# A two-layer kernel on one core: half of attention's value blocks moved from GpSimd to DMA

## The chip, the cores and the metric

The kernel runs on one core of a Trainium2 chip. The metric is the device time of one execution in microseconds (us). The median of three runs of the kernel before is 1261.54 us (1259.09 to 1262.31). One more execution was taken by the profiler; it ran 1256.79 us, and its span from the first to the last instruction is 1255.0 us. The engines are TensorE (PE), VectorE (DVE), ScalarE (ACT), GpSimd (POOL) and SyncE (SP); SP computes nothing here and issues DMAs.

## The reference, cut to what matters

Two layers work on 4 x 1024 tokens of 256 values. Layer 0 has a gated recurrence and a second recurrent block. Layer 1 has a differential attention and a mixture of experts. The change sits in layer 1's attention:

```python
q = (x @ Wq.T).reshape(b, n, H, D, 2).transpose(0, 1, 4, 2, 3).reshape(b, n, 2 * H, D) * scale
k = (x @ Wk.T).reshape(b, n, H, D, 2).transpose(0, 1, 4, 2, 3).reshape(b, n, 2 * H, D)
v = (x @ Wv.T).reshape(b, n, H, 2 * D).transpose(0, 2, 1, 3)
att = jnp.einsum('bnqd,bnkd->bnqk', q, k)
att = jax.nn.softmax(att.astype(jnp.float32), axis=-1)
att6 = att.reshape(b, n, 2, H, 2, H)
att2 = att6[:, :, 0, :, 0, :] - lam * att6[:, :, 1, :, 1, :]
out = jnp.einsum('bnah,bhnd->bnad', att2, v)
```

Each token attends over its own heads: for every token there is a 32 x 32 matrix of products of heads (H = 16 heads, two kinds, D = 8), a softmax over its rows, the difference of two 16 x 16 quarters, and a product with that token's 16 x 16 values. So attention is thousands of small independent products, one per token.

## The kernel before, in words

The tokens are worked on in two halves of 2048 tokens (h = 0 and 1). For each half `attention` runs and then `mlp`. Inside `attention` every engine has its own program, and semaphores order them. After the projections and transposes come 16 rounds (GB = 16), each over 128 tokens. What a round i does, engine by engine:

- SP spreads keys: `spread_k(i, s)` (L1251, issued at L1255) copies round i's keys in 4 DMAs of 32 partitions x 1 KB into the zeroed block-diagonal room `Kbd` (`l_k_room` in the trace). There are two buffers s; round i's copy waits until the scores of round i - 2 are done.
- PE computes `scores(i)` (L1501) as soon as the keys have landed and DVE has emptied the bank of scores. Then follow `combine` of an earlier round (L1514, the difference of the two kinds), `turn_o` (L1523, a transpose of the output) and `weigh` (L1535, attention times values). In step j of PE's loop stand scores(j+1), combine(j-2), turn_o(j-3), weigh(j-2).
- DVE does `clamp` (L1647), `lower` (L1654), two reductions to the row's bound (L1656, L1660), and then the previous round's `sums` (L1667 and the reciprocal L1669).
- POOL does `below_top` (L1302, the bound minus the scores), `normalize` of the previous round (L1310, times the reciprocal), and `spread_v` (L1319).
- ACT does `take_att` (a copy), `take_o` (a copy), `exponent` (L1371 and L1373), `take_pv` (a copy) and its own `spread_v` (L1380). The copies all carry the line of a helper, L1353.

The values need a block-diagonal room too, `Vbd` (`l_v_room`): for 8 groups G of 16 partitions each, the columns of block G hold the values of that group's rows and zero elsewhere. ACT writes blocks 0 to 3 (BY_ACT = 4) with a scale that is 1 or 0 per partition. POOL writes blocks 4 to 7 with one product with `maskV`, 128 partitions x 1024 elements, zeros included. Two buffers s alternate, so `spread_v(i)` waits for `weigh(i - 2)`.

Around the rounds stand POOL's memsets: L1289 clears `Kbd` early (`blank`), L1297 clears `attT` right before the rounds (`padded`).

Of the kernel before, what the change touches and what calls it, by code (L numbers as in the profile page):

```python
# [12 lines left out]
ALU = mybir.AluOpType  # L13
# [3 lines left out]
P = 128  # L17
# [5 lines left out]
TH = B * TJ  # L23
# [47 lines left out]
class Core:  # L71
# [13 lines left out]
    def sem(self, name):  # L85
        s = self.nc.alloc_semaphore(name)
        self.sems.append(s)
        return s
# [961 lines left out]
H_, D_, DV = 16, 8, 16  # L1050
NH = 2 * H_
GB = 16
G8 = P // GB
# [72 lines left out]
def attention(c, h, own):  # L1126
# [5 lines left out]

    nc = c.nc
    c.phase = f"at{h}_"
    AREA, BY_ACT = TH * DM, 4
    H1, area0 = c.HB[h], c.HB[1 - h].rearrange("p t n -> p (t n)")
    area1 = c.sb("area1", [P, 2 * AREA], ctx=own)
# [5 lines left out]
    VT = area1[:, AREA:].rearrange("p (g t d) -> p g t d", g=GB, t=TH)  # L1143
# [15 lines left out]
    xhat = area2[:, 0:TJ * DM].rearrange("p (t n) -> p t n", t=TJ)  # L1159
    Kbd = c.k_room[:].rearrange("p (s t g n) -> p s t g n", s=2, t=4, g=G8)  # L1160
    Vbd = c.v_room[:].rearrange("p s (t n) -> p s t n", t=TH)
    T = c.t_room[:].rearrange("p (s r n) -> p s r n", s=3, n=NH)
    top = c.sb("top", [P, 4 * G8, 2], ctx=own)
    mx = c.sb("mx", [P, 2, 4 * G8], ctx=own)
# [10 lines left out]
    QK0, HD0, V0, VT0, O0, F0, JOBS = 0, 16, 32, 40, 48, 56, 72  # L1175
# [6 lines left out]

        return sum(1 for m in range(n + 1) if by_act[m] == by_act[n])

    sem = lambda n: c.shared("attn_" + n)
    stats_ready, rstd_ready = sem("stats_ready"), sem("rstd_ready")
    xn_ready, h1_ready, xhat_ready = sem("xn_ready"), sem("h1_ready"), sem("xhat_ready")
    bias_added = sem("bias_added")
# [2 lines left out]
    blank = sem("blank")  # L1191
    bounded = sem("bounded")
    k_spread, vbd_ready = [sem(f"k_spread{s}") for s in range(2)], sem("vbd_ready")
    vbd_rest = sem("vbd_rest")
    s_ready, s_free, t_ready, e_ready, rz_ready = sem("s_ready"), sem("s_free"), sem("t_ready"), sem("e_ready"), sem("rz_ready")
    clamped, top_ready, mx_ready, summed = sem("clamped"), sem("top_ready"), sem("mx_ready"), sem("summed")
    norm_ready, cp_ready = sem("norm_ready"), sem("cp_ready")
    att_ready, pv_ready, o_ready = sem("att_ready"), sem("pv_ready"), sem("o_ready")
# [7 lines left out]
    def emptied_by(n, hh):  # L1206

        return (empty_a, hh * ACTS + emptied(n)) if by_act[n] else (empty_d, hh * DVES + emptied(n))

    def emptied_wait(eng, n, hh):  # L1210
        eng.wait_ge(*emptied_by(n, hh))

    def upto(i):

        return h * GB + i + 1
# [7 lines left out]
    with nc.Block() as block:  # L1223
# [25 lines left out]
        @block.sync  # L1249
        def _(sp):  # L1250

            def spread_k(i, s):

                for t in range(4):
                    sp.dma_start(Kbd[t::4, s, t], KT[t::4, i * G8:(i + 1) * G8, :]).then_inc(k_spread[s], 16)  # L1255

            sp.wait_ge(blank, h + 1)
            emptied_wait(sp, V0 - 2, h)
            emptied_wait(sp, V0 - 1, h)
            for i in range(2):  # L1260
                spread_k(i, i)
            for i in range(2, GB):
                sp.wait_ge(s_ready, upto(i - 2))
                spread_k(i, i % 2)
            sp.wait_ge(s_ready, upto(GB - 1))
            sp.dma_start(c.w1_in, c.d["w1"].rearrange("(k p) n -> p k n", p=P)).then_inc(w1_loaded, 16)
            sp.wait_ge(norm_ready, upto(GB - 1))
            sp.dma_start(c.w2_in, c.d["w2"].rearrange("(k p) n -> p k n", p=P)).then_inc(w2_loaded, 16)
            sp.dma_start(c.b2, c.d["rows"][ROW["b2_attn"]:ROW["b2_attn"] + 1, :].broadcast_to([P, DM])).then_inc(w2_loaded, 16)
            sp.wait_ge(w1_loaded, h * 16 + 16)  # L1270
            sp.wait_ge(w2_loaded, h * 32 + 32)

        @block.gpsimd
        def _(pool):
            order = Steps(pool, pool_order, h * (9 - 2 * EARLY))

            def rstd(n):
                kind, b = LN[n]
                pool.wait_ge(stats_ready, counted(n))
                order.then(pool.tensor_scalar(ve[:, kind], mv[:, kind, :, 1], EPS, None, ALU.add))  # L1280
                pool.tensor_tensor(rs[:, kind], ve[:, kind], c.mhalf[:, 0:TJ], ALU.pow).then_inc(rstd_ready, 1)

            for n in range(2 * EARLY, 8):
                rstd(n)


            pool.wait_ge(xhat_ready, h * B + B)
            order.did(pool.memset(top[:], FMAX))
            pool.memset(Kbd, 0.0).then_inc(blank, 1)  # L1289
            for b in range(B):  # L1290
                part = H1[:, b * TJ:(b + 1) * TJ, :]
                pool.tensor_tensor(part, part, c.bo1[:].unsqueeze(1).broadcast_to([P, TJ, DM]),
                                   ALU.add).then_inc(bias_added, 1)

            pool.wait_ge(empty_a, h * ACTS + emptied(O0 - 2))
            pool.wait_ge(empty_d, h * DVES + emptied(O0 - 1))
            pool.memset(attT, 0.0).then_inc(padded, 1)  # L1297

            def below_top(i):

                pool.wait_ge(mx_ready, upto(i))
                pool.tensor_tensor(T[:, i % 3], mx[:, i % 2].unsqueeze(2).broadcast_to([P, 4 * G8, NH]), T[:, i % 3],  # L1302
                                   ALU.subtract).then_inc(t_ready, 1)

            def normalize(i):

                pool.wait_ge(rz_ready, upto(i))
                if i >= 2:
                    pool.wait_ge(cp_ready, upto(i - 2))
                pool.tensor_tensor(PN[:, i % 2].rearrange("p k n a -> p n k a"),  # L1310
                                   T[:, i % 3].rearrange("p n (k a) -> p n k a", k=2),
                                   Z[:, i % 2].unsqueeze(2).unsqueeze(3).broadcast_to([P, 4 * G8, 2, H_]),
                                   ALU.mult).then_inc(norm_ready, 1)

            def spread_v(i, s):

                if i >= 2:
                    pool.wait_ge(pv_ready, upto(i - 2))
                pool.tensor_tensor(Vbd[:, s].rearrange("p t (G d) -> p t G d", d=DV)[:, :, BY_ACT:, :],  # L1319
                                   VT[:, i, :, :].unsqueeze(2).broadcast_to([P, TH, G8 - BY_ACT, DV]),  # L1320
                                   c.maskV[:, BY_ACT:].unsqueeze(1).unsqueeze(3).broadcast_to([P, TH, G8 - BY_ACT, DV]),
                                   ALU.mult).then_inc(vbd_rest, 1)

            spread_v(0, 0)
            spread_v(1, 1)
            for i in range(GB + 1):
                if i < GB:
                    below_top(i)
                if i:
                    normalize(i - 1)  # L1330
                if 2 <= i < GB:
                    spread_v(i, i % 2)

            for b in range(2):
                pool.wait_ge(ff_stats_ready, h * 2 + b + 1)
                if b:
                    pool.wait_ge(ff_rstd_ready, h * 2 + b)
                pool.tensor_scalar(c.ff_ve[:], c.ff_mv[:, b, :, 1], EPS, None, ALU.add).then_inc(ff_order, 1)
                pool.wait_ge(ff_order, h * 2 + b + 1)
                pool.tensor_tensor(c.ff_rs[:, b], c.ff_ve[:], c.mhalf[:, 0:TJ], ALU.pow).then_inc(ff_rstd_ready, 1)  # L1340

        @block.scalar
        def _(act):
# [25 lines left out]
            def exponent(i):  # L1369
                act.wait_ge(t_ready, upto(i))  # L1370
                act.activation(T[:, i % 3], T[:, i % 3], ACT.Relu).then_inc(bounded, 1)  # L1371
                act.wait_ge(bounded, upto(i))
                act.activation(T[:, i % 3], T[:, i % 3], ACT.Exp, scale=-1.0).then_inc(e_ready, 1)  # L1373

# [67 lines left out]
        def _(pe):  # L1442
# [5 lines left out]
            for b in range(B):  # L1448
# [8 lines left out]
                for t in range(TJ):  # L1457
                    n = QK0 + b * TJ + t
# [13 lines left out]
            for n in range(V0, VT0):  # L1472
                u, G = (n - V0) // 4, 2 * ((n - V0) % 4)
# [52 lines left out]
            def weigh(i, s):  # L1526

                pe.wait_ge(vbd_ready, upto(i))
                pe.wait_ge(vbd_rest, upto(i))
                pe.wait_ge(att_ready, upto(i))  # L1530
                if i >= 2:
                    pe.wait_ge(o_ready, upto(i - 2))
                for t in range(TH):
                    r, j = t // 4, t % 4
                    last = pe.matmul(PV[s][NH * j:NH * (j + 1), r * P:(r + 1) * P], attT[:, s, t, :], Vbd[:, s, t, :],  # L1535
                                     start=True, stop=True)
                last.then_inc(pv_ready, 1)
# [20 lines left out]
            for u in range(2):  # L1558
                pe.wait_ge(ok_ready, h * 2 + u + 1)
                for n in F[u]:  # L1560
                    k, G = (n - F0) // 2 % 2, 4 * ((n - F0) % 2)
# [6 lines left out]
                for n in PR[u]:  # L1568
                    bank_free(n)
                    for q in range(2):  # L1570
                        t = 8 * u + 2 * (n - PR[u][0]) + q
# [7 lines left out]
        def _(dve):  # L1579
# [61 lines left out]
            def clamp(i):  # L1641

                dve.wait_ge(s_ready, upto(i))
                if i >= 3:
                    dve.wait_ge(norm_ready, upto(i - 3))
                flat = T[:, i % 3].rearrange("p (r g) n -> p r (g n)", r=4)
                dve.tensor_scalar(flat, SC, 0.0, -FMAX, ALU.min, ALU.max).then_inc(clamped, 1)  # L1647

            def lower(i):

                t = T[:, i % 3]
                flat = t.rearrange("p (r g) n -> p r (g n)", r=4)
# [935 lines left out]
```

## Time and profile before

| What | us | Share of the span |
|---|---|---|
| Median of 3 runs | 1261.54 | |
| The profiled execution | 1256.79 | |
| Its span | 1255.0 | |
| PE busy | 1048.6 | 84% |
| DVE busy | 808.9 | 64% |
| ACT busy | 671.9 | 54% |
| POOL busy | 367.8 | 29% |

Busy shares are averages over very different stages. The 16 rounds of the first half's attention fill the stretch from about 464 to 562 us, those of the second half from about 776 to 874 us. In these two stretches the shares are unlike the table's, so the stage has to be read alone. "Idle before" in a row is the engine's own idle time just ahead of the instruction, with what ended it. A DMA's row on SP (SPq) shows how long SP was held to issue it, not how long the bytes took.

### The profile page before, as it was taken

The numbers are of one execution on the slowest core, as the hardware profiler recorded it, in microseconds if no ns is written. First come the engines' busy times: TensorE is split into PE (matmuls) and PEld (weight loads), VectorE is DVE, ScalarE is ACT, GpSimd is POOL, SyncE is SP. The second block draws the span as 40 slices with busy tenths as digits, with TensorE's granted clock in tenths as the row PEclk, the third lists the DMA queues.
The fourth block names the chain that finished last, engine by engine and source line by source line (L and its number), as shares of the span: only waits on it lengthen the run. The fifth ranks groups of instructions, "written<-read, shape, count | busy, mean of one in ns | idle before, by whom it ended". The sixth has DMA issues, their size and how long they took to land. (4 is left out here: it accounts for less than half of the span.)

```text
span 1255.0 us, 24346 instructions
## 1 busy us (share of the span) xinstructions
PE 1048.6 (84%) x9622; PEld 908.2 (72%) x9623; DVE 808.9 (64%) x1508; ACT 671.9 (54%) x1097; POOL 367.8 (29%) x307
## 2 busy tenths in 40 slices
PE   6979998998995887776899788776689979399996
PEld 5667887997994476665799547655579869299996
DVE  6795673658878059966766615996676465545554
ACT  6573642534423556884554354788455456355553
POOL 1000001100210318980110132898012021145553
PEclk9988998999997997998999899799799975599998
DMA  8050002000000000010000000002000049434441
GB/s 290 1 142 1 1 1 105 1 1 1 1 2 1 1 14 28 28 56 24 1 17 18 17 0 16 26 28 67 12 18 18 17 151 357 135 127 141 133 141 43
DMA packets 45658, 68.42 MB, mean 55 GB/s; under 512 B 5793, under 2 KB 37298, under 8 KB 45428
## 3 DMA queue, kind: packets, MB, share of 16 engines
q1 hardware_dynamic: 39224, 45.39, 11.0%
q0 software_dynamic: 4992, 19.54, 5.1%
q10 hardware_dynamic: 1344, 2.11, 0.5%
q8 instruction: 70, 1.15, 0.4%
q14 instruction: 28, 0.23, 0.1%
HBM read 46.02 MB, written 17.73 MB: 51 GB/s over the span
## 5 line engine op out<-in xcount | busy, mean ns | idle before, releaser
L1353 ACT COPY at_area<-at_work 128x512 f32<-128x512 f32 (+1 forms) x120 | 81.1, 719 | 88.4 <-PE at_work L1461 37.3
L1841 ACT ACTIVATE ml_rT<-ml_f,cols 128x512 fp32r<-128x512 f32 x64 | 44.3, 692 | 86.7 <-PE ml_f L48 86.7
L53 DVE TENSOR_TENSOR ml_rT<-ml_r_in,ml_rT 128x512 fp32r<-128x512 f32 x64 | 44.1, 689 | 66.2 <-ACT ml_r_in L1842 66.0
L2418 PE MATMUL moe_up<-moe_hsT,moe_w_up 128*128 128x128 f32 x624 | 77.3, 278 | 0.0
L2418 PEld LDWEIGHTS moe_up<-moe_hsT,moe_w_up 128*128 128x128 f32 x624 | 74.2, 195 | 0.1
L2432 PE MATMUL moe_dn<-moe_w,moe_aT 128*128 x312 | 73.8, 380 | 0.0
L1501 PE MATMUL at_work<-l_k_room,at_area 32*32 32x128 f32 x2048 | 48.8, 298 | 29.0 <-DVE l_t_room L1654 26.7
L46 PE MATMUL ml_f<-ml_w,ml_rT 128*128 128x256 f32 x256 | 72.7, 284 | 0.0
L48 PE MATMUL ml_f<-ml_w,ml_rT 128*128 128x256 f32 x256 | 72.4, 283 | 0.0
L47 PE MATMUL ml_f<-ml_w,ml_rT 128*128 128x256 f32 x256 | 72.4, 283 | 0.0
L1501 PEld LDWEIGHTS at_work<-l_k_room,at_area 32*32 32x32 f32 x2048 | 39.2, 112 | 38.1 <-issue 34.7
L824 ACT ACTIVATE ffn_G<-ffn_gp,cols 128x256 f32<-128x256 f32 x72 | 30.3, 472 | 66.0 <-PE ffn_gp L48 66.0
L1302 POOL TENSOR_TENSOR l_t_room<-at_mx,l_t_room 128x1024 f32<-128x1024 f32 x32 | 61.3, 1917 | 10.6 <-DVE at_mx L1660 10.6
L46 PE MATMUL ffn_gp<-ffn_hT,ffn_w 128*128 128x256 f32 x192 | 56.2, 293 | 6.7 <-DVE ffn_Y L994 4.4
L1310 POOL TENSOR_TENSOR at_area<-l_t_room,at_Z 128x1024 f32<-128x1024 f32 x32 | 61.4, 1918 | 0.7 <-DVE at_Z L1669 0.7
L1319 POOL TENSOR_TENSOR l_v_room<-at_area,maskV 128x1024 f32<-128x1024 f32 x32 | 60.7, 1898 | 2.9 <-PE at_work L1535 2.9
L2432 PEld LDWEIGHTS moe_dn<-moe_w,moe_aT 128*128 128x128 f32 x312 | 56.3, 190 | 6.3 <-issue 0.3
L2384 POOL DMA_INDIRECT out<-moe_ys,moe_token_out x39 | 39.4, 1010 | 67.5 <-DVE moe_ys L2503 67.5
L46 PE MATMUL ml_f<-ml_hT,ml_w 128*128 128x512 f32 x128 | 52.3, 408 | 7.8 <-DVE ml_hT L53 7.8
L2376 POOL DMA_INDIRECT moe_hs<-row_dram,moe_token_in x39 | 38.2, 979 | 57.9 <-POOLq L2101 46.3
L46 PE MATMUL gru_gp<-gru_hT,gru_wg 128*128 128x512 f32 x128 | 52.6, 411 | 2.9 <-DVE gru_SG L577 2.9
L47 PE MATMUL ffn_gp<-ffn_hT,ffn_w 128*128 128x256 f32 x192 | 54.9, 286 | 0.0
(364 smaller groups left out, 3259.1 us busy)
## 6 DMA issues: line engine op xcount, KB each, us to landing
row_dram<-X SPq DMA_DIRECT2D x16, 512.0 KB, 3.0
moe_w<-in_moe_w SPq DMA_DIRECT2D x16, 512.0 KB, 9.7
l_k_room<-at_area SPq DMA_DIRECT2D x128, 32.0 KB, 1.8
row_dram<-moe_hrow SPq DMA_DIRECT2D x8, 512.0 KB, 7.6
X<-in_x SPq DMA_DIRECT2D x6, 512.0 KB, 9.6
rows<-mod_rows_dram SPq DMA_DIRECT2D x1, 3072.0 KB, 11.4
w_ffn<-in_w_ffn SPq DMA_DIRECT2D x1, 2048.0 KB, 15.8
l_k_room<-in_w SPq DMA_DIRECT2D x2, 1024.0 KB, 5.0
```

Source lines behind the costliest of these rows:

```text
L46: pe.matmul(out, lhs[0], rhs[0], start=start, stop=False)
L47: pe.matmul(out, lhs[0], rhs[1], start=False, stop=False)
L48: return pe.matmul(out, lhs[1], rhs[0], start=False, stop=stop)
L53: return eng.tensor_tensor(low, x, high.bitcast(F32), ALU.subtract)
L1302: pool.tensor_tensor(T[:, i % 3], mx[:, i % 2].unsqueeze(2).broadcast_to([P, 4 * G8, NH]), T[:, i % 3], ALU.subtract).then_inc(t_ready, 1)
L1310: pool.tensor_tensor(PN[:, i % 2].rearrange("p k n a -> p n k a"), T[:, i % 3].rearrange("p n (k a) -> p n k a", k=2), Z[:, i % 2].unsquee ...
L1319: pool.tensor_tensor(Vbd[:, s].rearrange("p t (G d) -> p t G d", d=DV)[:, :, BY_ACT:, :], VT[:, i, :, :].unsqueeze(2).broadcast_to([P, TH, ...
L1353: return act.copy(out, in_)
L1501: last = pe.matmul(SC[NH * j:NH * (j + 1), q, g2 * P:(g2 + 1) * P], QT[rows, i * G8 + g, :], Kbd[rows, s, :, g, :], start=True, stop=True)
L1841: act.activation(rT[:, n % RING, 0, :], f1[:, n % 2, :], ACT.Relu, bias=c.cols[:, col:col + 1])
L2418: last = pe.matmul(up[:, j % 2, m, :], w_up[:, j % 2, k, m * P:(m + 1) * P], hsT[:, j % 2, k, :], start=(k == 0), stop=(k == KD - 1))
L2432: last = pe.matmul(dn[:, j % 2, 0:DM], aT[:, j % 2, m, :], w2[:, bass.ds(e, 1), m, :], start=(m == 0), stop=(m == HM // P - 1))
```

## The change

POOL no longer multiplies the values by a mask. Instead it clears blocks 4 to 7 of both buffers of `Vbd` once per half (a memset of 128 x 2048 elements, `vbd_zero`), and SP copies each group's 16 rows into its own block: 4 DMAs per round, each of 16 partitions x 16 pieces of 16 f32 (64 B a piece). What was zero stays zero, since every round writes the same places. Each buffer has a semaphore of its own, `v_spread[s]`, and PE's `weigh` waits for it in place of `vbd_rest`. ACT's blocks 0 to 3 are as before.

```diff
+            def spread_v(i, s):
+                for G in range(BY_ACT, G8):
+                    rows = slice(GB * G, GB * G + GB)
+                    sp.dma_start(Vbd[rows, s, :, G * DV:(G + 1) * DV], VT[rows, i]).then_inc(v_spread[s], 16)
+
             for i in range(2):
                 spread_k(i, i)
-            for i in range(2, GB):
-                sp.wait_ge(s_ready, upto(i - 2))
-                spread_k(i, i % 2)
+            sp.wait_ge(vbd_zero, h + 1)
+            emptied_wait(sp, O0 - 2, h)
+            emptied_wait(sp, O0 - 1, h)
+            for i in range(2):
+                spread_v(i, i)
+            for i in range(2, GB + 2):
+                if i < GB:
+                    sp.wait_ge(s_ready, upto(i - 2))
+                    spread_k(i, i % 2)
+                if i >= 4:
+                    sp.wait_ge(pv_ready, upto(i - 4))
+                    spread_v(i - 2, i % 2)
...
             pool.memset(attT, 0.0).then_inc(padded, 1)
+            pool.memset(Vbd[:, :, :, BY_ACT * DV:], 0.0).then_inc(vbd_zero, 1)
...
-            def spread_v(i, s):
-
-                if i >= 2:
-                    pool.wait_ge(pv_ready, upto(i - 2))
-                pool.tensor_tensor(Vbd[:, s].rearrange("p t (G d) -> p t G d", d=DV)[:, :, BY_ACT:, :],
-                                   VT[:, i, :, :].unsqueeze(2).broadcast_to([P, TH, G8 - BY_ACT, DV]),
-                                   c.maskV[:, BY_ACT:].unsqueeze(1).unsqueeze(3).broadcast_to([P, TH, G8 - BY_ACT, DV]),
-                                   ALU.mult).then_inc(vbd_rest, 1)
-
-            spread_v(0, 0)
-            spread_v(1, 1)
             for i in range(GB + 1):
                 if i < GB:
                     below_top(i)
                 if i:
                     normalize(i - 1)
-                if 2 <= i < GB:
-                    spread_v(i, i % 2)
...
                 pe.wait_ge(vbd_ready, upto(i))
-                pe.wait_ge(vbd_rest, upto(i))
+                pe.wait_ge(v_spread[s], (h * GB // 2 + i // 2 + 1) * 64)
```

How the queues look, first POOL's program from the first half's rounds on, in the kernel before. `l_v_room` is `Vbd`, `l_t_room` the scores, `at_area` (L1297) `attT` and (L1310) the normalized attention:

```order
63 L1297 MEMSET at_area 128x1024
64 L1319 TENSOR_TENSOR l_v_room<-at_area,maskV 128x16x64 x2
65 L1302 TENSOR_TENSOR l_t_room<-at_mx,l_t_room 128x1024 x2
66 L1310 TENSOR_TENSOR at_area<-l_t_room,at_Z 128x32x2x16
67 L1302 TENSOR_TENSOR l_t_room<-at_mx,l_t_room 128x1024
68 L1310 TENSOR_TENSOR at_area<-l_t_room,at_Z 128x32x2x16
69 L1319 TENSOR_TENSOR l_v_room<-at_area,maskV 128x16x64
```

The same place of the changed kernel (its lines L1319 and L1327 are `below_top` and `normalize`):

```order
63 L1313 MEMSET at_area 128x1024
64 L1314 MEMSET l_v_room 128x32x64
65 L1319 TENSOR_TENSOR l_t_room<-at_mx,l_t_room 128x1024 x2
66 L1327 TENSOR_TENSOR at_area<-l_t_room,at_Z 128x32x2x16
67 L1319 TENSOR_TENSOR l_t_room<-at_mx,l_t_room 128x1024
68 L1327 TENSOR_TENSOR at_area<-l_t_room,at_Z 128x32x2x16
```

Three long instructions a round have become two, and one memset stands ahead of the rounds in place of two products.

SP's program at the start of the first half's attention, in the kernel before (`l_k_room` is `Kbd`):

```order
27 L1255 DMA l_k_room<-at_area 32x256 x64
28 L1266 DMA l_k_room<-in_w 128x2x1024
29 L1268 DMA l_t_room<-in_w 128x8x256
30 L1269 DMA l_t_room<-in_rows 128x256
```

And in the changed kernel:

```order
27 L1257 DMA l_k_room<-at_area 32x256 x8
28 L1265 DMA l_v_room<-at_area 16x16x16 x8
29 L1257 DMA l_k_room<-at_area 32x256 x12
30 L1265 DMA l_v_room<-at_area 16x16x16 x4
31 L1257 DMA l_k_room<-at_area 32x256 x4
32 L1265 DMA l_v_room<-at_area 16x16x16 x4
```

The values of rounds 0 and 1 (8 DMAs) now stand ahead of the keys of round 2. From then on the keys of round i + 1 stand behind the values of round i - 2.

## Rows read from the trace of the kernel before

**Rows 1.** The profile's page, part 5, POOL's three instructions of a round.
```profile
L1302 POOL TENSOR_TENSOR l_t_room<-at_mx,l_t_room 128x1024 f32<-128x1024 f32 x32 | 61.3, 1917 | 10.6 <-DVE at_mx L1660 10.6
L1310 POOL TENSOR_TENSOR at_area<-l_t_room,at_Z 128x1024 f32<-128x1024 f32 x32 | 61.4, 1918 | 0.7 <-DVE at_Z L1669 0.7
L1319 POOL TENSOR_TENSOR l_v_room<-at_area,maskV 128x1024 f32<-128x1024 f32 x32 | 60.7, 1898 | 2.9 <-PE at_work L1535 2.9
```

**Rows 2.** Busy us by stretch: PE, PEld, DVE, ACT, POOL (x instructions), granted clock, DMA share, GB/s.
```profile
464.00:480.00 16.00, 7.02 (x256) 5.68 (x256) 13.81 (x16) 7.53 (x12) 10.78 (x7) 0.67 0.09 27
...
496.11:552.05 55.94, 41.33 (x1281) 33.80 (x1268) 53.33 (x61) 49.85 (x91) 55.94 (x31) 1.00 0.13 41
808.77:864.73 55.96, 40.47 (x1266) 33.25 (x1256) 53.15 (x60) 49.62 (x91) 55.96 (x31) 1.00 0.13 41
```

**Rows 3.** Who waited for whom, 484.9 to 557.6 us: total, times, longest.
```profile
ACT l_t_room L1371 <- POOL l_t_room L1302: 5.8, 10, 0.6
PE at_work L1501 <- DVE l_t_room L1654: 4.1, 10, 0.5
```

**Rows 4.** POOL in order of time: start us, us, what, idle before.
```profile
420.92 1.80 POOL L1289 MEMSET l_k_room<- 128x2048 f32 x1
...
464.34 0.95 POOL L1297 MEMSET at_area<- 128x1024 f32 x1 [32.39 <-DVE at_area L1240]
...
553.91 1.94 POOL L1302 TENSOR_TENSOR l_t_room<-at_mx,l_t_room 128x1024 f32<-128x1024 f32 x1
...
775.92 0.95 POOL L1297 MEMSET at_area<- 128x1024 f32 x1 [32.36 <-DVE at_area L1240]
...
866.58 1.91 POOL L1302 TENSOR_TENSOR l_t_room<-at_mx,l_t_room 128x1024 f32<-128x1024 f32 x1
```

**Rows 5.** DVE in order of time: `clamp` of some rounds, and the last bound.
```profile
475.56 1.16 DVE L1647 TENSOR_SCALAR l_t_room<-at_work 128x1024 f32<-128x1024 f32 x1
...
480.92 1.16 DVE L1647 TENSOR_SCALAR l_t_room<-at_work 128x1024 f32<-128x1024 f32 x1
...
486.88 1.22 DVE L1647 TENSOR_SCALAR l_t_room<-at_work 128x1024 f32<-128x1024 f32 x1 [0.46 <-PE at_work L1501]
...
492.71 1.16 DVE L1647 TENSOR_SCALAR l_t_room<-at_work 128x1024 f32<-128x1024 f32 x1
...
548.38 1.16 DVE L1647 TENSOR_SCALAR l_t_room<-at_work 128x1024 f32<-128x1024 f32 x1
...
552.09 0.22 DVE L1660 TENSOR_REDUCE at_mx<-at_top 128x32 f32<-128x64 f32 x1
...
788.43 1.16 DVE L1647 TENSOR_SCALAR l_t_room<-at_work 128x1024 f32<-128x1024 f32 x1
```

**Rows 6.** PE in order of time: scores (L1501) and weigh (L1535).
```profile
472.63 2.23 PE L1501 MATMUL at_work<-l_k_room,at_area 32*32 32x128 f32 x64 [2.67 <-DVE l_t_room L1654]
...
482.88 1.93 PE L1535 MATMUL at_work<-l_v_room,at_area 128*32 128x128 f32 x32 [0.56 <-ACT at_area L1353]
...
527.03 1.08 PE L1535 MATMUL at_work<-l_v_room,at_area 128*32 128x128 f32 x32 [0.98 <-ACT at_area L1353]
528.56 1.36 PE L1501 MATMUL at_work<-l_k_room,at_area 32*32 32x128 f32 x64 [0.45 <-DVE l_t_room L1654]
```

**Rows 7.** SP in order of time: start us, us SP was held, what, how many.
```profile
0.80 0.43 SPq L281 DMA_DIRECT2D gru_cT<-in_cT  x1
...
502.03 2.42 SPq L1255 DMA_DIRECT2D l_k_room<-at_area  x4
...
1023.31 0.96 SPq L2108 DMA_DIRECT2D moe_w<-in_moe_w  x1
```

**Rows 8.** Line L1255 alone: ns min/median/max of an issue, us to landing.
```profile
L1255 SPq DMA_DIRECT2D l_k_room<-at_area x128: 458/594/1565, 447.1 to 850.1; - x128
...
DMA to landing us min/median/max: 1.7/1.8/2.8
```

**Rows 9.** DMA traffic from 1.9 to 2.35 us.
```profile
DMA packets 381, 0.04 MB, mean 94 GB/s; under 512 B 345, under 2 KB 381, under 8 KB 381
```

More of the change, by code:

```diff
@@ L1134, in attention @@
     c.phase = f"at{h}_"
+    sem = lambda n: c.shared("attn_" + n)
     AREA, BY_ACT = TH * DM, 4
@@ L1161, in attention @@
     Vbd = c.v_room[:].rearrange("p s (t n) -> p s t n", t=TH)
+    vbd_zero = sem("vbd_zero")
+    v_spread = [sem(f"v_spread{s}") for s in range(2)]
     T = c.t_room[:].rearrange("p (s r n) -> p s r n", s=3, n=NH)
@@ L1183, in emptied @@
         return sum(1 for m in range(n + 1) if by_act[m] == by_act[n])
-    sem = lambda n: c.shared("attn_" + n)
     stats_ready, rstd_ready = sem("stats_ready"), sem("rstd_ready")
@@ L1193, in attention @@
     k_spread, vbd_ready = [sem(f"k_spread{s}") for s in range(2)], sem("vbd_ready")
-    vbd_rest = sem("vbd_rest")
     s_ready, s_free, t_ready, e_ready, rz_ready = sem("s_ready"), sem("s_free"), sem("t_ready"), sem("e_ready"), sem("rz_ready")
```

## The prediction, made before the changed kernel ran

> **What bounds the kernel now.** I read the page's groups of instructions first, then the busy time by stretch, and then single rounds in order of time. The page puts POOL at only 29% of the span, but its three products of a round take 1.92, 1.92 and 1.90 us, 32 times each [rows 1]. In the stretches of ten rounds POOL is busy 55.94 of 55.94 us and 55.96 of 55.96 us [rows 2]. So a round lasts 5.59 us and POOL alone sets it. DVE comes second with 53.33 us, or 5.33 a round, ACT with 49.85, PE with 41.33. The waits agree: ACT's exponent waits ten times for POOL's `below_top` [rows 3], and PE's scores wait only some 0.4 us a round for DVE, which is normal handover.
>
> What DVE could do if nothing held it can be seen before POOL has fallen behind: two `clamp`s stand 480.92 - 475.56 = 5.36 us apart [rows 5]. So with POOL out of the way a round can fall from 5.59 to 5.36 us and no further, though a third of POOL's work goes. The most that the change can bring is small.
>
> **The change part by part.**
>
> Removed: 32 products of 1.90 us, 60.7 us of POOL [rows 1]. A round of POOL falls to 1.92 + 1.92 = 3.8 us. DVE then sets the pace. The gain in the steady rounds is 5.59 - 5.36 = 0.23 us each.
>
> Added on POOL: one memset of 128 x 2048 per half. The same shape takes 1.80 us on L1289 [rows 4]. It replaces two products (3.75 us) ahead of round 0, whose `below_top` waits for DVE anyway, so POOL's part is free. But SP now waits for it: blocks are zero at 464.34 + 0.95 + 1.80 = 467.1 us in the first half and at 775.92 + 2.75 = 778.7 in the second [rows 4].
>
> Added on SP: 4 DMAs of 16 KB a round. What does an issue cost? The nearest row is SP's other copy from SBUF to SBUF, the keys: 0.594 us in the median, four in 2.42 us [rows 7, 8]. The low end is the load of `cT`, whose 128 x 2 x 2 pieces of 16 B are more and smaller pieces than one V copy has (256 of 64 B): it held SP for 0.43 us [rows 7]. The high end is the slowest load of this trace that was neither waiting for data nor the first: 0.96 us for 512 KB [rows 7]; the keys themselves once took 1.57 [rows 8]. I take 0.60, the keys' value, since source, target and queue are the same. Do the 64 B pieces hold up the DMA engines? While `cT` was loaded they passed 345 packets under 512 B in 0.45 us [rows 9]. That is 0.45 x 16 / 345 = 21 ns for one packet on one engine, so 256 pieces take 256 x 21 / 16 = 0.33 us, less than the issue.
>
> The row for the keys, of which one piece is 1 KB, shows landing 1.8 us after the issue [rows 8]. The Trainium skill, page "DMA: Bandwidth & Descriptors", section Specifications, asks for at least 512 B per transfer for full rate and says that below it the engine reads, modifies and writes; by that rule the 64 B pieces would cost more than their bytes. The small packets of rows 9 went through at 21 ns each, so the trace does not bear out a cost that matters here; what the rule would do is my second case.
>
> Eight issues a round are 8 x 0.6 = 4.85 us of SP with the gaps, under 5.36. So SP keeps up, at 90% of its time. It is also a chain: the values of round i - 2 wait for weigh(i - 4), and the keys of round i + 1 are queued behind them on SP. PE's scores wait for those keys, and everything else for the scores. From the end of that weigh: 0.1 + 2.4 (values) + 1.8 (start of the keys' fourth issue) + 1.8 (landing) = 6.1 us. Scores(i + 1) start two rounds later, minus the way from scores to the end of weigh. That way is 528.11 - 522.97 = 5.1 us today (weigh of rows 6, one round on a start at 528.56 - 5.59) and about 4.3 once ACT no longer waits for POOL. So 2 x 5.36 - 4.3 = 6.4 us are there for 6.1: the keys come in time, barely. In addition the next `clamp` has slack to late scores: today's scores end at 528.56 + 1.36 = 529.9 and the `clamp` behind them starts at 548.38 - 3 x 5.6 = 531.6, so some 1.5 us. In the steady state the copies are therefore hidden.
>
> At the start they are not. SP issues the keys of round 2 only after the 8 value copies: these run from 467.15 to 472.05, the keys' fourth issue starts at 473.9 and lands at 475.7. Today scores(2) start at 472.63 and take 2.23 us against 1.36 later [rows 6]; the granted clock of that stretch is 0.67 against 1.00 in the ten rounds [rows 2], so part of it ran at 1.2 GHz and not 2.4. Now they end at 475.85 + 2.23 = 478.1, and `clamp` of round 2 moves from 475.56 [rows 5] to 478.1. That is 2.5 us lost. In the second half the same sum gives 778.7 + 4.9 = 783.6, landing at 787.25, end of scores 789.65, against a `clamp` at 788.43 [rows 5]: 1.2 us lost.
>
> Then 13 rounds follow to the last. I give them 5.36 us each, and 1.1 us on top for two late links around rounds 4 and 5, which today's rows have too: 486.88 - 480.92 = 5.96 and 492.71 - 486.88 = 5.83, or 0.60 + 0.47 over 5.36 [rows 5]. Now it is the keys of round 5, queued behind values that wait for the slow first weigh (1.93 us [rows 6]), and the exponent behind it.
>
> Half 1: 478.1 + 13 x 5.36 + 1.1 = 548.9 for the last `clamp`. From there to the last `below_top` today's DVE takes 552.09 + 0.22 - 548.38 = 3.93 us [rows 5], and a handover: 552.9. Today it starts at 553.91 [rows 4]: a gain of 1.0 us. Half 2: 789.65 + 69.7 + 1.1 + 4.0 = 864.4 against 866.58 [rows 4]: a gain of 2.1. Behind the last `below_top` nothing changes (exponent, sum, normalize, combine, weigh, in this order, each waiting for the one ahead). The sum is 3.1 us.
>
> The profiled execution ran 1256.79 us, so 1253.7 for it by this sum. That execution was 4.75 us under the median of the runs, and the change does not touch what makes them differ. I carry the difference over: 1261.5 - 3.0 = **1258.5 us**, or 0.24% less.
>
> **The rivals.**
>
> *SP becomes the bound, and it gets slower.* With an issue of v us for a value copy, SP's round is 4v + 2.45 us. It passes DVE's 5.36 at v = 0.73. For it: the copies have three dimensions and 16 pieces per partition, the keys only one; at 0.594 the keys are already dearer than `cT`; the margin is 0.13 us. Against it: `cT` has more pieces and held SP for 0.43. At v = 0.8 a round is 5.65: 13 x (5.65 - 5.36) = 3.8 a half, and 8 x 0.2 = 1.6 more at the start, so 2 x 5.4 = 10.8 over my sum: 1269.3 us. At v = 0.96 it is 6.29: 2 x (12.1 + 2.9) = 30, 1288 us. The skill's rule on pieces under 512 B would work through this same mechanism. What it would cost is priced by the sum above.
>
> *The whole gap of POOL comes through: faster.* If the start is not late (issues near 0.43, so the keys of round 2 land 2 us earlier) and the rounds keep DVE's pace throughout, the last `below_top` starts at 486.88 + 11 x 5.36 + 4 = 549.8 and not 553.91. That is 4.1 a half, 8.2 in all: 1253.3 us. With v = 0.45 and the late links kept it is 1256.
>
> *Another engine takes POOL's place, and nothing changes.* ACT is busy 4.99 of 5.59 us [rows 2]; if its short waits for PE grow as POOL's wait goes, the round stays at 5.5 to 5.6. Then the late start is pure loss: 1261 to 1265 us. Against it: ACT's only large wait of a round is the one for POOL [rows 3].
>
> **How the numbers follow.** My sum has 45%, SP as the bound 27%, the whole gap 20%, another engine 8%. The likeliest gives 1258.5, with its own range 1255.5 to 1262. The range of 8 in 10 takes in the faster case to 1253.5 and the slower to v = 0.8: 1253.5 to 1270. A difference under about 0.3% (3.8 us) is no change for a measurement of this kernel. My sum is mostly below that: of its 45%, 14 are faster, 29 the same, 2 slower. SP as the bound: 25 slower, 2 the same. The whole gap: 19 faster, 1 the same. Another engine: 6 the same, 2 slower. Together 33% faster, 38% the same, 29% slower.
>
> **What would show it.** POOL's L1319 product gone, and gaps ahead of `below_top`, waiting for DVE. DVE's `clamp`s 5.36 us apart from round 6 on, its idle time near zero. Value copies with a median issue near 0.6 us, SP held for about 4.9 us a round; at 0.73 or more the second case holds. PE's scores of round 2 waiting for a DMA until about 475.8 and 787.4 us, 2.5 and 1.2 us late on DVE. Wrong I would be most plainly if scores waited for the keys in every round, or if rounds 6 to 15 did not get shorter at all.

## The result: 2.1% slower

The changed kernel took 1286.64 us in the median of 4 runs (1281.57 to 1291.72), the kernel before 1260.32 us in 4 runs. The ratio is 1.0211 with a 95% interval of 1.0181 to 1.0240. The prediction was 1258.5 us in a range of 1253.5 to 1270. So the time lies outside the range and on the other side of no change. The rival that comes nearest is the first one, in which SP makes the kernel slower. But its mechanism, SP as a plain rate, turned out to be the smaller part, and the price lies well over the point to which the range reached.

The profile after, first the page's groups (busy us, mean ns, idle before and what ended it):

```profile
span 1288.6 us, 24446 instructions
...
L1505 PE MATMUL at_work<-l_k_room,at_area 32*32 32x128 f32 x2048 | 54.2, 322 | 62.8 <-DMA l_k_room<-at_area 49.7
...
L1319 POOL TENSOR_TENSOR l_t_room<-at_mx,l_t_room 128x1024 f32<-128x1024 f32 x32 | 61.2, 1912 | 83.3 <-DVE at_mx L1664 83.3
...
L1327 POOL TENSOR_TENSOR at_area<-l_t_room,at_Z 128x1024 f32<-128x1024 f32 x32 | 61.2, 1913 | 15.8 <-DVE at_Z L1673 15.6
```

Against [rows 1]: the product with the mask is gone and POOL now stands idle 83.3 us ahead of `below_top`, where it was 10.6. The room was made. But PE's scores (L1505) have 62.8 us of idle time before them, and 49.7 of it was ended by the copy of the keys. In the kernel before nearly all of the scores' idle time was ended by DVE, and the keys ended none that is listed there or in [rows 3]:

```profile
L1501 PE MATMUL at_work<-l_k_room,at_area 32*32 32x128 f32 x2048 | 48.8, 298 | 29.0 <-DVE l_t_room L1654 26.7
```

SP's two lines, in the view of one line (ns min/median/max of an issue, then who waited, then landing). The values first:

```profile
L1265 SPq DMA_DIRECT2D l_v_room<-at_area x128: 585/618/1960, 467.4 to 905.1; - x128
...
DMA to landing us min/median/max: 1.9/2.2/3.7
```

The keys:

```profile
L1257 SPq DMA_DIRECT2D l_k_room<-at_area x128: 459/594/1854, 447.4 to 888.8; - x128
...
  PEld at_work L1505: 62.1, 24
  PE at_work L1505: 49.7, 21
DMA to landing us min/median/max: 1.7/1.8/3.8
```

The value copies themselves are waited for by nobody. What is late are the keys. In the median their own issue and landing are as in [rows 8] (0.594 and 1.8 us); the slowest landing is 3.8 us where it was 2.8. That they are late chiefly because of where they stand in the queue is what the first experiment below shows.

Where the 33.6 us between the two spans went, read from DVE's rows. In the first half `clamp` of round 0 starts at 466.12 now and 465.79 before. These are the `clamp`s of rounds 2 and 15:

```profile
479.82 1.23 DVE L1651 TENSOR_SCALAR l_t_room<-at_work 128x1024 f32<-128x1024 f32 x1 [3.81 <-PE at_work L1505]
...
565.00 1.22 DVE L1651 TENSOR_SCALAR l_t_room<-at_work 128x1024 f32<-128x1024 f32 x1 [2.00 <-POOL at_area L1327]
...
810.00 1.23 DVE L1651 TENSOR_SCALAR l_t_room<-at_work 128x1024 f32<-128x1024 f32 x1 [1.50 <-PE at_work L1505]
...
894.26 1.22 DVE L1651 TENSOR_SCALAR l_t_room<-at_work 128x1024 f32<-128x1024 f32 x1 [2.49 <-PE at_work L1505]
```

From round 0 to round 2 that is 13.7 us against 9.8 in [rows 5], so 3.9 lost at the start. From round 2 to round 15 it is 85.2 against 548.38 - 475.56 = 72.8 us, so 12.4 lost. In the second half the same stretches lose 1.6 and 11.6 us. Together 29.5. The rest lies from the first half's last `clamp` to the second half's first (3.4), ahead of the first `clamp` (0.3) and behind the last (0.4). A round now lasts 6.55 and 6.48 us in the mean and not 5.60. The loss is in the steady rounds, then, and the late start is a sixth of it.

### The profile page after: what moved, and what is told of

The parts are those of the page before. It is cut to its first block and busy times, and to the rows that moved or that the text cites. A ratio compares the mean times of both kernels' runs of the same rounds, so it can differ in the third digit from the quotient of the medians.

```text
span 1288.6 us, 24446 instructions
## 1 busy us (share of the span) xinstructions
PE 1062.5 (82%) x9622; PEld 918.9 (71%) x9623; DVE 809.9 (63%) x1508; ACT 669.5 (52%) x1097; POOL 313.4 (24%) x277
## 5 line engine op out<-in xcount | busy, mean ns | idle before, releaser
L1505 PE MATMUL at_work<-l_k_room,at_area 32*32 32x128 f32 x2048 | 54.2, 322 | 62.8 <-DMA l_k_room<-at_area 49.7
L1505 PEld LDWEIGHTS at_work<-l_k_room,at_area 32*32 32x32 f32 x2048 | 42.1, 119 | 72.9 <-DMA l_k_room<-at_area 56.0
L1319 POOL TENSOR_TENSOR l_t_room<-at_mx,l_t_room 128x1024 f32<-128x1024 f32 x32 | 61.2, 1912 | 83.3 <-DVE at_mx L1664 83.3
L1327 POOL TENSOR_TENSOR at_area<-l_t_room,at_Z 128x1024 f32<-128x1024 f32 x32 | 61.2, 1913 | 15.8 <-DVE at_Z L1673 15.6
L46 PE MATMUL ffn_gp<-ffn_hT,ffn_w 128*128 128x256 f32 x192 | 56.4, 294 | 6.4 <-DVE ffn_Y L994 4.2
L47 PE MATMUL ffn_gp<-ffn_hT,ffn_w 128*128 128x256 f32 x192 | 55.1, 287 | 0.0
L48 PE MATMUL ffn_gp<-ffn_hT,ffn_w 128*128 128x256 f32 x192 | 55.1, 287 | 0.0
L1384 ACT ACTIVATE l_v_room<-at_area,maskV 128x256 f32<-128x256 f32 x128 | 54.3, 499 | 1.1 <-DVE at_area L1242 1.1
## 6 DMA issues: line engine op xcount, KB each, us to landing
moe_w<-in_moe_w SPq DMA_DIRECT2D x16, 512.0 KB, 10.3
```

The source lines that it names most:

```text
L46: pe.matmul(out, lhs[0], rhs[0], start=start, stop=False)
L47: pe.matmul(out, lhs[0], rhs[1], start=False, stop=False)
L48: return pe.matmul(out, lhs[1], rhs[0], start=False, stop=stop)
L1384: last = act.activation(Vbd[:, s, :, G * DV:(G + 1) * DV], VT[:, i, :, :], ACT.Copy, scale=c.maskV[:, G:G + 1])
L1505: last = pe.matmul(SC[NH * j:NH * (j + 1), q, g2 * P:(g2 + 1) * P], QT[rows, i * G8 + g, :], Kbd[rows, s, :, g, :], start=True, stop=True)
```

## How a round goes wrong

SP in order of time (start, us held, copies):

```profile
519.16 3.28 SPq L1265 DMA_DIRECT2D l_v_room<-at_area  x4
522.48 2.54 SPq L1257 DMA_DIRECT2D l_k_room<-at_area  x4
528.47 3.10 SPq L1265 DMA_DIRECT2D l_v_room<-at_area  x4
```

PE at the same place:

```profile
514.40 1.37 PE L1505 MATMUL at_work<-l_k_room,at_area 32*32 32x128 f32 x64 [1.40 <-DMA l_k_room<-at_area]
515.70 1.20 PE L1518 MATMUL at_tp<-combine,at_area 128*64 128x64 f32 x32
516.83 0.66 PE L1527 MATMUL at_work<-ident,at_area 128*128 128x128 f32 x4
517.57 1.08 PE L1539 MATMUL at_tp<-l_v_room,at_area 128*32 128x128 f32 x32
521.88 2.25 PE L1505 MATMUL at_work<-l_k_room,at_area 32*32 32x128 f32 x64 [3.23 <-DMA l_k_room<-at_area]
524.06 2.03 PE L1518 MATMUL at_work<-combine,at_area 128*64 128x64 f32 x32
526.02 1.12 PE L1527 MATMUL at_tp<-ident,at_area 128*128 128x128 f32 x4
527.06 1.33 PE L1539 MATMUL at_work<-l_v_room,at_area 128*32 128x128 f32 x32
```

From the start of the scores to the end of weigh a fast step takes 518.65 - 514.40 = 4.25 us, as I had reckoned (4.3). Then PE stands idle 3.23 us for keys, and the next step takes 528.39 - 521.88 = 6.5 us. The busy time by stretch has the clock (the figure behind POOL's) of one fast step and of this one:

```profile
508.70:513.10 4.40, 4.17 (x132) 3.42 (x132) 4.30 (x6) 3.08 (x7) 3.79 (x2) 1.00 0.19 34
521.80:528.40 6.60, 6.52 (x139) 5.36 (x144) 3.89 (x4) 1.99 (x4) 2.19 (x3) 0.56 0.13 27
```

The granted clock is 0.56 where it was 1.00: most of the step ran at 1.2 GHz and not 2.4, after PE had waited. So a wait for keys can cost twice, once as itself and once as a slower step behind it. That is read from what follows what, over the rounds from 5 on. After each of the nine waits for keys of up to 1.7 us the step ran at a granted clock of 1.00. After nine of the ten waits of 2.0 to 4.0 us it ran in part at the lower level. One did not:

```profile
839.97 1.37 PE L1505 MATMUL at_work<-l_k_room,at_area 32*32 32x128 f32 x64 [3.00 <-DMA l_k_room<-at_area]
```

The values that wait for the end of that weigh (SP idle from 525.0 to 528.47) are then late too, and with them the next keys. That is how a small deficit becomes a large one.

Where does the deficit come from? It has two parts. One is the landing. Of the four key copies that this wait of 3.23 us was for (issued from 516.5 to 519.2 us), three landed 1.9 us after their issue and the last after 3.3:

```profile
  PE at_work L1505: 3.2, 1
...
DMA to landing us min/median/max: 1.9/1.9/3.3
```

That is about 1.5 of the 3.23 us. The three other waits of 2.8 us and more that had so late a key behind them (3.1 to 3.8 us to land) are those of rounds 11 and 15 and of the second half's round 15; the waits of 3.5 and 3.0 us had none.

The other part is the issue. Four value copies took 3.28 and 3.10 us of SP, where I had put 2.4. The median issue is 0.618, to which 0.04 of gap comes; but some issues are much longer. Over all 128 value copies the mean is 0.72 us. The kernel before had such issues too: in its second half the mean of the 64 key issues is 0.66, the median 0.59. They coincide with another transfer. The rows of DMA traffic from 514.0 to 514.5 us show it:

```profile
DMA packets 7, 0.02 MB, mean 35 GB/s; under 512 B 5, under 2 KB 6, under 8 KB 6
...
q8 instruction: 1, 0.02, 15.4%
q1 hardware_dynamic: 6, 0.00, 1.1%
```

And SP there:

```profile
514.58 1.31 SPq L1265 DMA_DIRECT2D l_v_room<-at_area  x1
```

The stretch from 500 to 545 us holds seven such loads of instructions (kind "instruction", 0.02 MB each), begun in the half microseconds from 502.5, 509.5, 514.0, 519.5, 528.5, 534.5 and 543.0. Six of them coincide with one of the six long issues of that stretch (503.13, 510.18, 514.58, 519.84, 529.15, 534.86), and there is no long issue without one. The same holds for all 256 key and value copies of this trace: 50 issues overlap such a load and take 0.98 us in the mean, the others 0.61; each of the 25 issues over 0.9 us is among the 50. The 22 landings that took over 3 us overlap such loads too. That one causes the other is read from this coincidence and is not shown: no run here takes the loads of instructions away.

## The experiments

Each of the first four runs was made to separate three theories. A: the chain, in which values wait for a weigh, the next keys wait behind them on SP, and the scores for the keys. B: SP's plain working time. C: the 64 B pieces are slow on the DMA engines.

### Keys first

```diff
-            for i in range(2):
-                spread_v(i, i)
-            for i in range(2, GB + 2):
+            for i in range(2, GB + 3):
                 if i < GB:
                     sp.wait_ge(s_ready, upto(i - 2))
                     spread_k(i, i % 2)
-                if i >= 4:
-                    sp.wait_ge(pv_ready, upto(i - 4))
-                    spread_v(i - 2, i % 2)
+                if i >= 5:
+                    sp.wait_ge(pv_ready, upto(i - 5))
+                if i >= 3:
+                    spread_v(i - 3, (i - 3) % 2)
```

> The changed kernel, with one thing moved on SP: the keys of a round are issued ahead of the value copies that wait for a weigh (the values of round i-3 follow the keys of round i, and no longer those of i-2). Same DMAs, same number. Theory A (the chain: values wait for a weigh, the next keys wait behind them on SP, the scores for the keys) expects no wait of the scores for keys any more and the time near that of the kernel before, 1252 to 1262 us. Theory B (SP's plain working time, 8 issues of 0.65 us and the occasional long one, some 5.9 us a round) expects rounds of about 5.9 us and 1268 to 1275. Theory C (pieces of 64 B are slow on the DMA engines) expects no change, about 1285.

Measured: 1260.99 us (10 runs), ratio to the kernel before 1.0031 (1.0013 to 1.0049). The order alone takes back nearly all of the loss: 25.7 us by the medians, about 23 by the ratios (2.1% lost becomes 0.3%). The two differ because the kernel before measured 1260.32 us beside the changed kernel and 1258.20 beside this one. What is left is small but clear of the interval. Who waited in this kernel, from 500 to 556 us (total, times, longest):

```profile
POOL l_t_room L1318 <- DVE at_mx L1663: 16.9, 10, 2.4
PEld at_work L1504 <- DMA l_k_room<-at_area: 5.7, 6, 1.5
PE at_work L1504 <- DVE l_t_room L1657: 4.7, 6, 1.1
...
PE at_work L1504 <- DMA l_k_room<-at_area: 2.4, 2, 1.2
...
PE at_tp L1538 <- DMA l_v_room<-at_area: 0.8, 1, 0.8
...
PE at_work L1538 <- DMA l_v_room<-at_area: 0.6, 1, 0.6
```

Theory A had expected no wait for keys; 2.4 us are left on PE (5.7 on its weight loads), beside 1.4 us for values. From round 5 to round 12 of the first half the `clamp`s stand 5.36 us apart, and the next two steps are 6.1 and 6.4 us. By its mean issues SP's work of a round is 5.8 us, more than 5.36, and its lead runs out. That is theory B, and it is the smaller part: rounds near its 5.9 us came only when the lead was gone (5.8 us each in the last three steps of the second half), and its 1268 to 1275 us did not come. C is out: the pieces are the same.

### No copies at all

```diff
-            for i in range(2):
-                spread_v(i, i)
-            for i in range(2, GB + 2):
-                if i < GB:
-                    sp.wait_ge(s_ready, upto(i - 2))
-                    spread_k(i, i % 2)
-                if i >= 4:
-                    sp.wait_ge(pv_ready, upto(i - 4))
-                    spread_v(i - 2, i % 2)
+            for i in range(2, GB):
+                sp.wait_ge(s_ready, upto(i - 2))
+                spread_k(i, i % 2)
...
-                pe.wait_ge(v_spread[s], (h * GB // 2 + i // 2 + 1) * 64)
+                pe.wait_ge(vbd_zero, h + 1)
```

> The changed kernel without its value copies: blocks 4 to 7 stay zero, so half of the products with the values is left out of the result; the instructions of all engines but SP are unchanged. It shows what the room that POOL gives up is worth when nothing is paid for it. All theories: DVE sets the pace, rounds of 5.36 to 5.4 us, the last below_top some 4 us earlier in each half, 1251 to 1254 us. If it stays at 1258 or more, another engine takes POOL's place and the change could never have won.

Measured: 1249.83 us (8 runs), ratio 0.9943 (0.9922 to 0.9963). This kernel leaves out half of the products with the values. DVE's `clamp`s in it:

```profile
503.18 1.16 DVE L1645 TENSOR_SCALAR l_t_room<-at_work 128x1024 f32<-128x1024 f32 x1
...
508.53 1.16 DVE L1645 TENSOR_SCALAR l_t_room<-at_work 128x1024 f32<-128x1024 f32 x1
...
513.89 1.16 DVE L1645 TENSOR_SCALAR l_t_room<-at_work 128x1024 f32<-128x1024 f32 x1
```

They stand 5.35 and 5.36 us apart, as read from the two early `clamp`s of [rows 5]. So POOL's room is worth 8.4 us if nothing is paid for it (the prediction's third case had 8.2), and no other engine takes POOL's place short of DVE.

### Pieces of 1 KB

```diff
+    copies = c.sb("copies", [P, 2, TH * DV], ctx=own)
...
-                    sp.dma_start(Vbd[rows, s, :, G * DV:(G + 1) * DV], VT[rows, i]).then_inc(v_spread[s], 16)
+                    sp.dma_start(copies[rows, s], VT[rows, i].rearrange("p t d -> p (t d)")).then_inc(v_spread[s], 16)
```

> The changed kernel, with each value copy going as pieces of 1 KB (one per partition) into an unused buffer in place of 16 pieces of 64 B per partition; number, bytes, order and waits of the DMAs are unchanged, and the blocks 4 to 7 stay zero. Theories A and B (order and issue time on SP) expect 1280 to 1288 us, at most some us less through a landing of 1.8 and not 2.2 us. Theory C (small pieces) expects under 1268.

Measured: 1283.25 us (4 runs, 1270.95 to 1287.92), ratio 1.0221 (1.0182 to 1.0260). This kernel too leaves out the values of blocks 4 to 7. Sixteen times fewer and larger pieces change nothing that can be told from the changed kernel's 1.0211. Theory C falls. The Trainium skill, page "DMA: Bandwidth & Descriptors", section Specifications, asks for at least 512 B for the full rate. The size of the pieces made no difference to the time here, where the DMA engines were far from full: in the changed kernel they were 14 and 15% busy from 466 to 578 and from 797 to 908 us.

### Only the start

```diff
-            for i in range(2):
-                spread_v(i, i)
             for i in range(2, GB + 2):
                 if i < GB:
                     sp.wait_ge(s_ready, upto(i - 2))
                     spread_k(i, i % 2)
+                if i == 2:
+                    spread_v(0, 0)
+                    spread_v(1, 1)
```

> The changed kernel, with the keys of round 2 issued ahead of the values of rounds 0 and 1; all else in the old order. It takes away the late start alone, which the trace shows as 4.4 us in the first half (clamp of round 2) and 1.6 in the second. If the late start is a fixed loss on top: 1279 to 1282. If later rounds are paced by the chain anyway and take up the gain: no change, 1284 to 1287.

Measured: 1280.68 us (4 runs), ratio 1.0210 (1.0167 to 1.0252). The median is 6 us lower, the ratio is the same, and the interval is as wide as the effect that was asked for: not told apart. In its trace round 2 is hardly late any more (clamps of rounds 0 and 2 stand 10.3 and 11.1 us apart in the two halves, 9.8 and 11.1 in the kernel before), but rounds 2 to 15 take 82.5 and 76.9 us against 72.8 and 72.6 there, so the chain still costs. A repaired start does not repair the change.

### Fewer blocks by DMA

Three kernels let POOL multiply some of blocks 4 to 7 as before (`multiply_v`, with the old wait `vbd_rest`) and copy only the rest by DMA. `BY_POOL` is 2, 3 or 2 below:

```diff
-    AREA, BY_ACT = TH * DM, 4
+    AREA, BY_ACT, BY_POOL = TH * DM, 4, 2
...
-                for G in range(BY_ACT, G8):
+                for G in range(BY_ACT + BY_POOL, G8):
...
+                pe.wait_ge(vbd_rest, upto(i))
```

> Keys issued first on SP as in the run with that order, and only blocks 6 and 7 copied by DMA (2 copies a round); POOL multiplies blocks 4 and 5 by the mask (about 0.97 us in place of 1.90). POOL's round is 3.8 + 1.0 = 4.8 us, SP's 6 issues or 3.9 us, both under DVE's 5.36. Theory A (order and length of SP's queue against the time of two rounds) expects DVE's pace throughout and 1250 to 1253 us. If the copies cost by being there at all (DMA engines, memory, landing), it stays at 1256 to 1262.

Measured: 1250.80 us (6 runs), ratio 0.9939 (0.9925 to 0.9954).

> As the run with two blocks, with only block 7 copied by DMA and POOL multiplying blocks 4 to 6 (about 1.43 us). POOL's round is 5.25 us, just under DVE's 5.36; SP has 5 issues or 3.2 us. Theory A: 1250 to 1254 us, about like two blocks. If POOL at 98% of the round still holds DVE up now and then: 1254 to 1257.

Measured: 1249.67 us (5 runs), ratio 0.9932 (0.9919 to 0.9945). POOL's product of three blocks, over the whole run, took this long:

```profile
L1336 POOL TENSOR_TENSOR l_v_room<-at_area,maskV 128x768 f32<-128x768 f32 x32 | 46.9, 1469 | 2.9 <-PE at_work L1553 2.0 <-PE at_tp L1553 0.9
```

> The changed kernel's order on SP (next keys behind the values), with only 2 value copies a round, POOL multiplying the other two blocks. Theory A prices the loop as weigh to keys landed, plus scores to the end of weigh, over two rounds: two copies fewer take 1.3 us out of a loop of about 12, which is 0.65 us of a round, some 17 us of the 26 that the change lost, and 0.65 x 2 more at the start: 1258 to 1266 us. A theory in which DMA pieces and not the queue's length matter expects half the loss gone, about 1272.

Measured: 1250.57 us (4 runs), ratio 0.9946 (0.9931 to 0.9961). This one missed every expectation on the good side. With the changed kernel's own order, two copies less a round turn 26 us lost into 7 us gained. Its waits from 500 to 550 us say why:

```profile
PEld at_work L1519 <- DMA l_k_room<-at_area: 8.7, 8, 1.6
...
PE at_work L1519 <- DVE l_t_room L1673: 3.4, 4, 1.1
PE at_work L1519 <- DMA l_k_room<-at_area: 3.3, 4, 1.4
```

Keys are late here too, in most rounds, but by at most 1.6 us. DVE's `clamp` has about that much slack, and its rounds of the first half stand at 5.36 to 5.42 us from round 2 to round 14. PE does not idle long, and from 500 to 550 us its clock is granted in full. The loss is not in proportion to the copies: under the slack it is nothing, over it the rounds and the clock both go.

### ACT takes a block

```diff
-    AREA, BY_ACT = TH * DM, 4
+    AREA, BY_ACT = TH * DM, 5
```

> The kernel before, without any value copy by DMA, with the split moved by one block: ACT writes five blocks (0.43 us more a round), POOL three (0.47 less). POOL's round is 5.1 to 5.25 us, ACT's 5.42 and so just over DVE's 5.36. Expected: rounds of about 5.45, 1255 to 1258 us; it tells whether POOL's room is better given to ACT than to the DMA queue. If ACT's waits for PE add to its work: 1260 or more.

Measured: 1253.19 us (7 runs), ratio 0.9966 (0.9953 to 0.9979), better than expected. The kernel before with one number changed gains about half of what is to be had, without a DMA. In its trace nearly all rounds are at 5.36 us, not 5.45. From the first `clamp` to the end of the last weigh its two halves take 192.1 us together, like those of the kernel without copies (192.1), against 199.2 in the kernel before. So what it falls short of the best lies outside the rounds; why is not tested.

### The queue's length alone

```diff
                 for G in range(BY_ACT + BY_POOL, G8):
                     rows = slice(GB * G, GB * G + GB)
+                    sp.dma_start(copies[rows, s], VT[rows, i, 0]).then_inc(copied[s], 16)
                     sp.dma_start(Vbd[rows, s, :, G * DV:(G + 1) * DV], VT[rows, i]).then_inc(v_spread[s], 16)
```

> Two value copies a round in the changed kernel's order (1250.6 us without more), and ahead of each one more DMA of 16 pieces of 64 B into an unused buffer, for which nothing waits. SP's queue has its 8 issues a round back, the DMA engines get a sixteenth of the bytes and pieces of the two copies they stand for. If the loss is the time that SP needs to issue what stands ahead of the keys: 1278 to 1288 us. If it is the pieces or their landing: 1250 to 1256.

Measured: 1280.08 us (4 runs), ratio 1.0176 (1.0142 to 1.0210). What the tiny copies cost on SP:

```profile
L1268 SPq DMA_DIRECT2D at_copies<-at_area x64: 532/604/1704, 469.0 to 892.4; - x64
```

Two copies of 1 KB a round, which nothing waits for, bring back 29.5 us. An issue of 1 KB holds SP for 0.60 us in the median, one of 16 KB for 0.62. So neither bytes nor pieces nor the values' own landing makes the loss. This run alone does not tell SP's time from the mere number of DMAs; keys first does, with as many DMAs as the changed kernel and hardly a loss. What costs is SP's time ahead of the keys. No run issues the value copies from another engine's queue.

### Three blocks

`BY_POOL` is 1, so POOL multiplies one block, in the changed kernel's order.

> The changed kernel's order with 3 value copies a round, POOL multiplying one block (0.5 us). The loop from weigh to scores and back lies 0.65 us under that of the changed kernel, whose rounds came to 6.6 and 6.5 us in the mean. With a loop that just exceeds two rounds of 5.36 us only where SP's long issues fall: 1254 to 1266 us. If each copy costs its share, as on a line from 1250.6 at two to 1286.6 at four: 1268.

Measured: 1261.21 us (10 runs, 1255.76 to 1271.01), ratio 1.0036 (1.0009 to 1.0063). That lies in the range for a loop just over two rounds. In its trace the two halves differ: rounds 2 to 15 take 79.2 us in the first and 70.5, DVE's pace almost throughout, in the second. With two, three and four copies the medians are 1250.6, 1261.2 and 1286.6 us: 10.6 for the third, 25.4 for the fourth (11 and 22 by the ratios).

## Why the prediction was wrong, point by point

- *POOL is the bound, DVE is next at 5.36 us.* Right, shown by the run without copies, which also rules out another engine in POOL's place. The two late links of 1.1 us stand in that run's first half (6.03 and 5.82 us) and not in its second.
- *The gain if nothing is paid: 8.2 us.* Right: 8.4 us (7.2 by the ratio).
- *The DMA engines are not the limit.* Right as to bytes and pieces, shown by the 1 KB pieces and by the tiny copies.
- *An issue costs 0.60 us, so SP keeps up at 4.85 us a round.* This term failed. The median was near (0.618), but a sum over a queue wants the mean, with gaps, and I had the maximum of 1.57 in [rows 8] before me and set it aside. With 0.72 for a value copy, 0.66 for keys as in the second half of the kernel before, and 8 gaps of 0.04, a round of SP is 5.8 us and over DVE's 5.36. By my own formula for the rival that is where it gets slower. The high end of 0.96 us was read wrong as well: the load of `in_wmod` at 5.59 us of the same trace held SP for 2.28 us, with no wait ahead of it in the program and not the first.
- *The way from weigh to the landed keys takes 6.1 us, and 6.4 are there, so the copies are hidden.* This is the step that failed and decided. I saw the chain, worked it out with medians throughout, found 0.3 us of margin and called it hidden. The values' issues took 3.28 and 3.10 us, and keys landed up to 3.8 us after their issue, against the 1.8 taken. That makes 7 us, and up to 9 with the latest landing, for the 6.4 that are there. A loop with so little margin has to be priced with the tail of its parts.
- *The price of the rival: 10.8 us over my sum at 0.8 us per issue.* Too small, because it took SP as a plain rate. At the mean of 0.72 that rate would give 13 x (5.8 - 5.36) x 2 = 11 us, and keys first lost 11.2 us against no copies. But that agreement is luck. The `clamp`s of rounds 2 and 15 of the first half, keys first and then no copies:

```profile
476.11 1.16 DVE L1650 TENSOR_SCALAR l_t_room<-at_work 128x1024 f32<-128x1024 f32 x1
...
548.65 1.16 DVE L1650 TENSOR_SCALAR l_t_room<-at_work 128x1024 f32<-128x1024 f32 x1
...
475.24 1.16 DVE L1645 TENSOR_SCALAR l_t_room<-at_work 128x1024 f32<-128x1024 f32 x1
...
546.60 1.16 DVE L1645 TENSOR_SCALAR l_t_room<-at_work 128x1024 f32<-128x1024 f32 x1
```

  These stretches differ by 1.2 us (72.5 and 71.4), those of the second half by 1.3: SP starts with a lead that lasts for most of the rounds. With what stands around them, up to the end of the last weigh, it is 3.8 of the 9.8 us between the two spans. The other 6.0 lie outside the rounds, and their cause is not tested. The larger loss, the 23 to 26 us that the order makes, is the wait in the queue and PE's slower clock behind it, and neither was in the price. So the upper end of the range was too low as well.
- *A late start of 2.5 and 1.2 us.* The mechanism was right, the size low: 3.9 and 1.6 us, with one issue of 1.65 us among the first eight.
- *1.5 us of slack ahead of `clamp`.* Right, by the run with two copies, where keys are up to 1.6 us late and DVE's rounds stay at 5.36 us.

## What to carry to other kernels

Work that moves to DMA is not free while it is hidden from the engines: it moves into an in-order queue, and each of the DMAs here, of 1 to 32 KB from SBUF to SBUF, cost the issuing engine 0.6 to 0.75 us in the mean. Before putting a DMA that waits for something late in a round ahead of one that the next round needs early, look at the order; here the order alone was worth 23 to 26 us, and halving the number of value copies 33 to 36 us. The best version found takes the bound off POOL only as far as DVE's pace asks: one or two blocks by DMA, 1249.7 to 1250.8 us, 0.5 to 0.7% faster than the kernel before.

## What the runs showed of the hardware that was not expected

An issue on SP took 0.60 us in the median for 1 KB in 16 pieces, 0.594 for 32 KB in 32 pieces and 0.618 for 16 KB in 256 pieces. Among these three neither bytes nor pieces set it. About one issue in ten of the changed kernel took 0.9 to 2 us, each time while instructions were being loaded on another queue. And a wait of 3.2 us of PE was followed by a step at a granted clock of 0.56, which took 6.5 us and not 4.25; after a wait of 3.0 us elsewhere the clock stayed at 1.00.
